# A GRU, a state-space scan, attention and a feed-forward block: input groups, decays, 1/rms and skip terms in another order

### What is the reference?

```python
# x: (32, 32, 256), cond: (32, 256); B, T, D = 32, 32, 256
def cell(h, x_t):                       # GRU, T = 32 steps in sequence
    i_r, i_z, i_n = split(x_t @ W_ih + b_ih); h_r, h_z, h_n = split(h @ W_hh + b_hh)
    r, z = sigmoid(i_r + h_r), sigmoid(i_z + h_z)
    return (1 - z) * tanh(i_n + r * h_n) + z * h
u = scan(cell, cond, x)
delta = softplus(u @ W_delta @ W_dt + b_dt)            # state-space part, 16 states
h[t] = exp(-delta * exp(A_log)) * h[t-1] + delta * (u @ W_B) * u
x = x + einsum(h, u @ W_C) + u * D                     # D: the skip term
scale, shift = split(cond @ W_emb + b_emb)
xn = x * rsqrt(mean(x * x) + 1e-6) * g_norm * (1 + scale) + shift
q, k, v = heads(xn @ W_qkv)                            # 16 heads of 16
q, k = rms_norm(q, g_q), rms_norm(k, g_k)
o = softmax(q @ k.T / 4) @ v; z = o + o @ W_out
hid = layer_norm(gelu(silu(ternary_linear(z, w1, b1))))
return x + ternary_linear(hid, w2, b2)
```

### What does the change do?

Input group 1 moves from step 0 to step 1, group 2 from step 1 to step 4. In steps that have both, ScalarE does the decays before the copy of the step bias. Chunk seven's softplus work is split over steps 28 and 29. The skip terms of the last three chunks move from GpSimd to ScalarE, `du` of the last chunk from VectorE to GpSimd, and the activation table load ahead of the last two decays. The squares for 1/rms are taken in two parts. q and k are computed from `xm` = x2T times the modulation; the factor 1/rms and the shift's part, now a product of 4 columns per block instead of 128, are applied to them afterwards on VectorE. Some filling matmuls are moved or dropped.

```diff
-        INPUT_GATES = {0: 1, 1: 2, 5: 3}
+        INPUT_GATES = {1: 1, 4: 2, 5: 3}
...
-        PARTS = {CHUNKS[k][1] + 2: k for k in range(THIRD)} | {28: THIRD, 31: SECOND}
+        PARTS = {CHUNKS[k][1] + 2: k for k in range(THIRD)} | {31: SECOND}
...
             def in_rows(s):
 
-                return s == 0 or s - 1 in ENDS or s - 1 in INPUT_GATES or s - 1 in (STEP_WEIGHT, MODULATION)
+                return s < GROUPS or s - 1 in ENDS or s == 6 or s - 1 in (STEP_WEIGHT, MODULATION)
...
-                elif u == 2:
-                    pe.wait_ge(scan_ready[SECOND], nth(SECOND, Q, Q))
                 for q in range(Q):
                     if u < 2 * Q:
-                        pe.matmul(qk_columns(u), qk_weight(q, u), shift[:, q], start=(q == 0 and u % 2 == 0), stop=False,
-                                  skip_group_check=True)
+                        pe.matmul(shift_of(u), qk_weight(q, u), all_b(shift[:, q])[:, :, 0], start=(q == 0), stop=(q == Q - 1), skip_group_check=True)
...
+            def half_of_qk(half):
+
+                for q in range(Q):
+                    pe.wait_ge(scaled_ready, q + 1)
+                    for u in (2 * half, 2 * half + 1):
+                        mm = pe.matmul(qk_columns(u), qk_weight(q, u), xm[:, q], start=(q == 0 and u % 2 == 0), stop=(q == Q - 1), skip_group_check=True)
+                mm.then_inc(raw_psum, 1)
...
-            for u in (0, 1, 4):
+            for u in range(2 * Q + 1):
                 shift_part(u)
             pe.wait_ge(modT_ready, 1)
             pe.wait_ge(du_ready[LAST], nth(LAST, 1, 1))
-            keep_clock(SPARE_5, 3)
+            keep_clock(SPARE_5, 6)
             pe.wait_ge(fed_ready[LAST], nth(LAST, Q, Q))
             keep_clock(SPARE_5, 3)
-            for u in (2, 3):
-                shift_part(u)
...
-            pe.wait_ge(sq_ready, 1)
+            pe.wait_ge(sq_ready, 2)
...
+            for half in range(Q):
+                half_of_qk(half)
             pe.wait_ge(vT_ready[LAST], nth(LAST, 1, 1))
...
-            keep_clock(R_BANK, 3)
-
-            for u in range(2 * Q):
-                if u == 0:
-                    pe.wait_ge(xn_ready, 1)
-                for q in range(Q):
-                    mm = pe.matmul(qk_columns(u), qk_weight(q, u), xn[:, q], start=False, stop=(q == Q - 1),
-                                   skip_group_check=True)
-                if u % 2 == 1:
-                    mm.then_inc(raw_psum, 1)
...
+            def squares(part):
+
+                act.wait_ge(x2_ready, (FOURTH + 1, len(CHUNKS))[part])
+                at = (slice(0, EARLY), slice(EARLY, T))[part]
+                act.activation(sq[:].rearrange("p q (b t) -> p q b t", b=BL)[:, :, :, at], x2T[:, :, :, at], ACT.Square).then_inc(sq_ready, 1)
+
+            def skip_slices(k):
+
+                t0, t1 = CHUNKS[k]
+                act.wait_ge(x2_ready, k - 1)
+                act.wait_ge(h_ready, t1)
+                for q in range(Q):
+                    term = act.activation(slices(k)[:, N, q], hidden_all(k)[:, q], ACT.Identity, scale=cols[:, D_SKIP + q:D_SKIP + q + 1])
+                term.then_inc(skip_ready[k], 1)
+                act.activation(slices(k)[:, N + 1], xT[:, :, t0:t1].rearrange("p q t b -> p q b t"), ACT.Copy).then_inc(skip_ready[k], 1)
...
             for s in range(T):
                 gates(s)
-                if s in TAKE_STEPS:
-                    act.wait_ge(vT_ready[TAKE_STEPS[s]], nth(TAKE_STEPS[s], 1, 1))
-                    set_step_bias()
...
                 if s in DECAYS:
                     decays(DECAYS[s])
+                if s in TAKE_STEPS:
+                    act.wait_ge(vT_ready[TAKE_STEPS[s]], nth(TAKE_STEPS[s], 1, 1))
+                    set_step_bias()
...
+                if s == MAGNITUDES_THIRD:
+                    magnitudes(THIRD)
+                if s == MAGNITUDES_THIRD + 1:
+                    exponentials(THIRD)
...
+            skip_slices(THIRD)
             parts_of_step(LAST)
             scale_modulation()
             sign(3)
+            act.preload_act_table_set("natural_log_exp_and_others")
             decays(SECOND)
             decays(LAST)
-            act.preload_act_table_set("natural_log_exp_and_others")
-            for i in (4, 5):
-                weight_sum(i)
-
-            act.wait_ge(x2_ready, len(CHUNKS))
-            act.activation(sq[:], x2T[:].rearrange("p q b t -> p q (b t)"), ACT.Square).then_inc(sq_ready, 1)
+            skip_slices(SECOND)
+            skip_slices(LAST)
+            weight_sum(4)
+            squares(0)
+            weight_sum(5)
+            squares(1)
...
-            inputs(dve, LAST)
...
             for q in range(Q):
-                dve.tensor_tensor(all_b(xn[:, q]), x2T[:, q], mod[:, q].unsqueeze(2).broadcast_to([P, BL, T]), ALU.mult).then_inc(xm_ready, 1)
+                dve.tensor_tensor(all_b(xm[:, q]), x2T[:, q], mod[:, q].unsqueeze(2).broadcast_to([P, BL, T]), ALU.mult).then_inc(scaled_ready, 1)
             dve.wait_ge(rstd_ready, 1)
-            dve.wait_ge(xm_ready, Q)
-            dve.tensor_tensor(xn[:], xn[:], rstd[:].unsqueeze(1).broadcast_to([P, Q, TOK]), ALU.mult).then_inc(xn_ready, 1)
+            for half in range(Q):
+                dve.wait_ge(raw_psum, half + 1)
+                dve.tensor_tensor(raw[:, half], banks[:, 2 + half, 0:2 * TOK].rearrange("p (u c) -> p u c", u=2),
+                                  rstd[:].unsqueeze(1).broadcast_to([P, 2, TOK]), ALU.mult).then_inc(scaled_ready, 1)
+                dve.wait_ge(scaled_ready, Q + 2 * half + 1)
+                by_token = raw[:, half].rearrange("p u (b t) -> p (u b) t", b=BL)
+                dve.tensor_tensor(by_token, by_token, banks[:, 2, D + 2 * half * BL:D + 2 * (half + 1) * BL].unsqueeze(2).broadcast_to([P, 2 * BL, T]),
+                                  ALU.add).then_inc(scaled_ready, 1)
+            dve.tensor_tensor(xn[:], xm[:], rstd[:].unsqueeze(1).broadcast_to([P, Q, TOK]), ALU.mult).then_inc(xn_ready, 1)
...
             fed_states(SECOND)
-            skip_slices(THIRD)
+            inputs(pool, LAST)
             add_halves(THIRD)
-            skip_slices(SECOND)
             carry(pool, LAST)
```

More of the change, by code:

```diff
@@ L162, in build @@
         rstd = sb("rstd", [P, TOK])
+        xm = sb("xm", [P, Q, TOK])
+        raw = sb("raw", [P, 2, Q, TOK])
         xn = sb("xn", [P, Q, TOK])
@@ L244, in build @@
         sq_ready, ssq_psum, ln_ready, rstd_ready = sem("sq_ready"), sem("ssq_psum"), sem("ln_ready"), sem("rstd_ready")
-        xm_ready, xn_ready = sem("xm_ready"), sem("xn_ready")
+        scaled_ready, xn_ready = sem("scaled_ready"), sem("xn_ready")
         raw_psum, usq_ready, ums_psum, uln_ready = sem("raw_psum"), sem("usq_ready"), sem("ums_psum"), sem("uln_ready")
@@ L365, in ternary_weight, with shift_of @@
             return (w1i[:].rearrange("p q c -> p (q c)"), w2i[:].rearrange("p q c -> p (q c)"))[w]
+        def shift_of(u):
+            return banks[:, 2, D + u * BL:D + (u + 1) * BL]
         def all_b(tile):
@@ L370, in build @@
         FILL_FROM, SCAN_END_0 = 2, 10
+        EARLY = CHUNKS[FOURTH][1]
         STEP_WEIGHT = 2
-        INPUT_GATES = {0: 1, 1: 2, 5: 3}
+        INPUT_GATES = {1: 1, 4: 2, 5: 3}
         MEAN_WEIGHT, TAKE_MEAN = 20, 20
@@ L379, in build @@
         SHIFT_ACT = 29
+        MAGNITUDES_THIRD = 28
         SOFTPLUS = {CHUNKS[k][1] + 4: k for k in range(THIRD)} | {30: THIRD}
-        PARTS = {CHUNKS[k][1] + 2: k for k in range(THIRD)} | {28: THIRD, 31: SECOND}
+        PARTS = {CHUNKS[k][1] + 2: k for k in range(THIRD)} | {31: SECOND}
         DECAYS = {CHUNKS[k][1] + 5: k for k in range(THIRD)} | {31: THIRD}
@@ L737, in _ @@
                           stop=True).then_inc(ums_psum, 1)
+            pe.wait_ge(xn_ready, 1)
             for q in range(Q):
@@ L837, in parts_of_step, with magnitudes @@
             def parts_of_step(k):
+                magnitudes(k)
+                exponentials(k)
+            def magnitudes(k):
                 n = Q * columns(k)
@@ L847, in parts_of_step, with exponentials @@
                                ACT.Relu).then_inc(vrelu_ready[k], 1)
+            def exponentials(k):
+                n = Q * columns(k)
                 act.wait_ge(vabs_ready[k], nth(k, 1, 1))
@@ L945, in _ @@
             for u in range(2):
-                act.wait_ge(raw_psum, u + 1)
-                act.activation(sq_u[:, u], banks[:, 2 + u, 0:Q * TOK].rearrange("p (q c) -> p q c", q=Q), ACT.Square).then_inc(usq_ready, 1)
+                act.wait_ge(scaled_ready, Q + 2 * u + 2)
+                act.activation(sq_u[:, u], raw[:, u], ACT.Square).then_inc(usq_ready, 1)
             for u in range(2):
@@ L1176, in _ @@
             for half in range(Q):
-                raw = banks[:, 2 + half, 0:2 * TOK].rearrange("p (u c) -> p u c", u=2)
                 dve.wait_ge(urs_ready, half + 1)
```

(5 more changed lines are left out.)

### Where does the old version spend its time?

How to read it: one execution, slowest core, us unless ns; L and a number is a source line. 1 busy time by engine, 2 the same in 40 slices (tenths; PEclk the granted TensorE clock), 3 DMA queues, 4 the chain that set the end, 5 groups by cost and what they waited for, 6 DMA issues and landing times.

```text
span 129.5 us, 6449 instructions; the slowest of 8 cores (125.2 to 129.5 us)
## 1 busy us (share of the span) xinstructions
PE 105.4 (81%) x2665; PEld 71.0 (55%) x2665; DVE 90.0 (70%) x290; ACT 67.3 (52%) x271; POOL 63.4 (49%) x124
## 2 busy tenths in 40 slices
PE   6963799898989889898889897839986979659671
PEld 6921556665766676667666665526644845413130
DVE  1033145657688788888898897989985097679981
ACT  3002026466674765666637768656714566139740
POOL 6000400005557659488799899798891007311120
PEclk9999779999999999999999999985699999999999
DMA  2895010123223241231321401105788500000001
GB/s 25 221 280 157 12 31 14 48 61 93 51 82 89 53 132 51 73 102 43 106 69 48 146 24 47 45 8 168 197 229 273 148 3 0 5 8 0 0 0 41
DMA packets 10338, 10.30 MB, mean 80 GB/s; under 512 B 2754, under 2 KB 9410, under 8 KB 10308
## 3 DMA queue, kind: packets, MB, share of 16 engines
q1 hardware_dynamic: 10308, 9.88, 27.5%
HBM read 9.68 MB, written 0.19 MB: 76 GB/s over the span
## 4 chain that ended last, share of the span: by engine, by line
DVE 38%; PE 20%; issue 10%; POOL 10%; ACT 9%; DMA 7%; SPq 3%; DVEq 1%; POOLq 0%
DMA ident<-in_ident 7%; PE banks L589 6%; DVE state L1078 5%; DVE units L1021 4%; DVE n_pre L1014 4%; DVE rn L1011 4%; ACT n_tanh L830 3%; DVE soft L1064 3%; DVE x2T L1096 2%; POOL fed L415 2%; POOL read L432 2%; PE banks L547 2%; PE banks L538 2%; POOL rate L399 2%; PE banks L663 2%
## 5 line engine op out<-in xcount | busy, mean ns | idle before, releaser
L589 PE MATMUL banks<-w_hh,units 128*4 128x64 f32 x1536 | 28.4, 222 | 7.6 <-DVE units L1028 5.7
L589 PEld LDWEIGHTS banks<-w_hh,units 128*4 128x4 f32 x1536 | 22.0, 88 | 15.4 <-DVE units L1028 12.4
L822 ACT ACTIVATE r_tanh<-banks 128x64 f32<-128x64 f32 x32 | 7.1, 223 | 27.3 <-PE banks L589 27.1
L554 PE MATMUL banks<-gi,ident 128*128 128x64 f32 (+1 forms) x108 | 19.2, 295 | 0.2 <-ACT r_tanh L822 0.2
L663 PE MATMUL banks<-w1i,ident_b 128*128 128x512 bf16 x62 | 16.2, 394 | 3.2 <-DVE h_pre L1267 1.2
L432 POOL TENSOR_TENSOR read<-state,bc_all 128x256 f32<-128x256 f32 (+1 forms) x16 | 13.2, 825 | 8.7 <-DVE state L1078 8.5
L399 POOL TENSOR_TENSOR rate<-soft,a_pos 128x512 f32<-128x512 f32 (+1 forms) x7 | 8.9, 1277 | 17.1 <-DVE soft L1064 17.1
L554 PEld LDWEIGHTS banks<-gi,ident 128*128 128x128 f32 x108 | 14.7, 189 | 4.2 <-issue 0.4
L1011 DVE SCALAR_TENSOR_TENSOR rn<-r_tanh,banks 128x64 f32<-128x64 f32 x32 | 6.9, 216 | 9.1 <-ACT r_tanh L822 4.8
L415 POOL TENSOR_TENSOR fed<-du,bc_all 128x256 f32<-128x256 f32 (+1 forms) x16 | 12.8, 826 | 0.3 <-POOL du L408 0.2
L1021 DVE STREAM_TRANSPOSE units<-n_tanh 128x64 f32<-128x64 f32 x32 | 9.4, 294 | 4.4 <-ACT n_tanh L830 1.3
(11 more groups left out here) (173 smaller groups left out, 182.9 us busy)
## 6 DMA issues: line engine op xcount, KB each, us to landing
w_raw<-in_w SPq DMA_DIRECT2D x16, 128.0 KB, 3.5
bc_all<-bc_rows SPq DMA_DIRECT2D x12, 128.0 KB
w_ih<-in_w_ih SPq DMA_DIRECT2D x1, 768.0 KB, 5.8
w_hh<-in_w_hh SPq DMA_DIRECT2D x3, 256.0 KB, 8.3
w_qkv<-in_w_qkv SPq DMA_DIRECT2D x6, 128.0 KB, 3.2
w_emb<-in_w_emb SPq DMA_DIRECT2D x4, 128.0 KB, 3.3
b_all<-in_b SPq DMA_DIRECT2D x1, 512.0 KB, 4.2
ln_g_all<-in_ln_g SPq DMA_DIRECT2D x1, 512.0 KB, 4.2
```

Source lines behind the costliest of these rows:

```text
L554: return pe.matmul(banks[:, bank, 0:c1 - c0], ident[:, t0:t0 + P], gi[:, s // GROUP, c0:c1], start=True, stop=False, skip_group_check=True)
L589: mm = pe.matmul(banks[32 * j:32 * j + BL, bank, 0:GATE], h_of(s, q), w_hh[:, gate, q, j], start=False, stop=(q == Q - 1), skip_group_chec ...
```

### How long did it take before?

| | us |
|---|---|
| time before, median of 2 runs | 130.03 (129.84 to 130.21) |
| profiled execution, its own time | 131.53 |
| its span, slowest core (core 5) | 129.5 |
| spans of the eight cores | 125.2 to 129.5 |
| PE / PEld busy | 105.4 / 71.0 |
| DVE busy | 90.0 |
| ACT busy | 67.3 |
| POOL busy | 63.4 |
| chain that ended last, share by engine | DVE 38%, PE 20%, issue 10%, POOL 10%, ACT 9%, DMA 7% |

### What was predicted before the run?

One chain through the recurrence (TensorE gate matmuls, ScalarE tanh, VectorE scan) was taken to bound the kernel. Terms 2.3 + 0.8 + 0.25 + 0.25 + 0.4 = 4.0 us, taken as 3.7: 126.3 us, range 125.0 to 127.9.

### Did it help?

The edit saved 0.85% of the run time.

The changed kernel takes 129.68 us (median of 43 runs, 128.08 to 131.19), the kernel before 130.76 us (42 runs, 129.19 to 132.40). The ratio is 0.9915, 95% interval 0.9894 to 0.9936: about 1.1 us faster, where 3.7 us were forecast. The range, 125.0 to 127.9, missed it. The ratios of this document leave out executions in which one die (four cores) ran over 1% longer at a lower clock, or which took over 1.5% more than the fastest of their kernel; the profiled execution of the kernel before, 131.53 us, is one of these.

A forecast was written before the change was run, and what follows sets the result against it.

The forecast's parts named there:

- the input groups' term: First steps: with group 1 one step later, steps 1 and 2 start earlier, saving 2.4 to 3.0 us; net 2.3 us.
- group 2 at step 4: Recurrence, step 4: the input group moved there costs about 0.3 us, set against the saving in the first steps.
- Decays ahead of the bias copy: Recurrence, once per chunk: VectorE's scan no longer waits behind the 0.24 us bias copy; five chunks, 0.8 us.
- the split softplus work: Recurrence: splitting chunk seven's softplus work gives another 0.25 us.
- The tail up to the last sum: Tail: taking du (0.62 us) from VectorE saves only about 0.25 us, as GpSimd is free for it late.
- 1/rms behind q and k: Tail: 2.05 us of matmuls no longer wait for 1/rms, but VectorE gains two passes over each half; about 0.3 us.
- the shorter last square: Tail, squares for 1/rms: a shorter last square saves 0.1 us.
- The skip terms on ScalarE: Tail: the skip terms fit into ScalarE's idle time.
- q and k would run at half clock: Tail, way to a slower kernel: fewer filling matmuls halve the clock there, adding 2.05 us; slower overall given 0.03.

### Why was the prediction wrong?

The direction was right. The size was not: 3.7 us were forecast and 1.1 us measured (129.68 against 130.76 us, ratio 0.9915, interval 0.9894 to 0.9936). The gain came from the recurrence (0.7 us in the mean over the cores) and from computing q and k ahead of 1/rms (0.6 us). Two things account for the difference: the input groups' term was taken from one core and was mis-sized, and the change made TensorE late with the squares, which the sum did not hold.

**The input groups (forecast 2.3 us): the step that failed most.** The prediction took its saving from the wait for a load, and from the gate matmuls of step 2 starting at 18.59 us, on core 5. That was the slowest core of an execution of 131.53 us, against a median of 130.76. There steps 1 to 6 took 17.08 us; on cores 2 and 4 they took 14.1 us, since the load was there in time, and those could gain nothing. With the groups moved, steps 1 to 6 take 15.36 us in the mean instead of 15.45: the first period (from one scan of the GRU's state to the next) falls from 3.60 to 2.76 us, but the second grows from 2.42 to 2.69 and the fifth from 2.16 to 2.63. The groups' matmuls are only moved, and with the groups put back in the changed kernel the periods and the sum of 15.45 return. In the time the move is worth more, because it helps the slowest core: moved alone, the groups gave 0.85 us (ratio 0.9935, 0.9891 to 0.9979), with the slowest core 0.5 us faster in the mean of the runs and the average core 0.1 us; put back in the changed kernel, they cost about 0.5 us (0.9954 against 0.9915). No trace shows a smaller worst case for certain: it is 15.85 us in the changed kernel instead of 17.08, but 18.42 us with the groups moved alone. Two costs ate into the saving. In place of the wait for the load, TensorE paused behind step 0 for nothing that the profile names, 0.36 to 1.20 us on the eight cores of the changed kernel and 1.98 us on one core with the groups moved alone. And group 2 at step 4 costs 0.45 us (a period of 2.61 instead of 2.16), not 0.3.

**Decays ahead of the bias copy, and the split softplus work (forecast 0.8 and 0.25 us): right in kind, somewhat less in size.** The forecast counted five chunks; four steps gained, from 2.30 to 2.36 us in the mean down to 2.16 to 2.20, together 0.6 us. The step of the first chunk, at 2.17 us, had nothing to lose. The step with the split softplus work went from 2.37 to 2.16 us. The 25 later periods together are 0.71 us shorter in the mean.

**The tail up to the last sum (forecast 0.25 us): the size came out**, 12.48 to 12.27 us. No run separates the move of `du` from the other edits of this stretch.

**1/rms behind q and k (forecast 0.3 us, and 0.1 us from the shorter last square): right in kind, under-sized.** From the squares' matmul to the first logits 5.80 us pass instead of 6.38. Where TensorE was in time, the squares' matmul starts 0.36 us after the last sum instead of 0.50. The skip terms on ScalarE cost nothing that the trace shows: the last square starts 0.04 us after its sum ends.

**TensorE late with the squares (not in the sum): 0.7 us in the mean, 1.3 us on the worst core.** The squares' matmul started 0.50 us after the last sum before the change on all cores; after it, 1.45 to 1.83 us on five cores and 0.36 on three. TensorE was at half clock for 9.0 us in the mean around this stretch instead of 4.3. Fifteen filling matmuls, three of them new, stood in front of the squares, and four to ten of them, by core, ran at half clock, 0.43 us apart instead of 0.22. From the squares on the work is one chain of nearly the same length on every core (25.0 us from the first logits to the end), so the delay goes to the end. The cause of the longer half clock is the width of the shift's products: with 128 columns in place of 4, and all the filling kept, it was 4.3 us again, no filling matmul ran at half clock, and the squares waited 0.36 us on every core (ratio 0.9866, 0.9808 to 0.9923). With the 4-column products at their old place and the old filling it stayed at 9.4 us. That is shown in the traces; in the time these kernels do not come apart (0.9866 and 0.9892, overlapping intervals). The prediction did name the clock, but in the wrong place: it feared that q and k would run at half clock for want of filling. That is what happened only when all filling before the squares was taken away (3.62 us instead of 1.95, ratio 0.9964); in the change itself the clock was back for q and k on all cores, and the price was the queue ahead of them.

Forecast and measured by stage, in means over the cores: of the sum of 4.0 us the groups gave 0.1 instead of 2.3, the recurrence 0.7 instead of 1.05, the tail 0.2 instead of 0.25, and q, k and 1/rms 0.6 instead of 0.4; the late squares took 0.7. Another 0.2 us came from the first state, which was complete earlier though no edit lies ahead of it. That makes 1.1 us. It matches the measured 1.1 us of the slowest core partly by luck: in single executions the slowest core changes, and between these two it gained 2.2 us. How the parts divide on the slowest core of each run stays open; so does what the pause in the first steps waits for.

### What carries over to other kernels?

A wait for a load in the first microseconds was here a property of one core in one execution (steps 1 to 6 took 14.1 to 17.1 us by core): read such a wait on all cores before it enters a sum, and look where the moved work goes. When matmuls are narrowed to save work, look at what the granted clock does behind them; work that looks free at full clock, filling above all, became a queue at half clock here, with an instruction of the path at its end. Filling bought the clock (half clock lasted 15.4 us without it, 9.0 with it) and cost the queue, so both have to be read: the granted clock by stretch, and whether the first useful matmul behind the filling still carries a wait.

### What did the runs show of the hardware?

- TensorE can count as busy all the time and stay at half clock: on core 3 of the changed kernel 2.00 of 2.00 us, with weight loads 1.91 of 2.00, at a clock of 0.50, during sixteen 128x4 products. Sixteen 128x4 products took 3.41 us at half clock, and sixteen 128x128 products 3.67 (1.85 and 1.82) on a core that was at half clock for most of them. At full clock eight took 0.95 and 1.05 us (128x4 with the narrow products at their old place, core 0; 128x128 with the wide ones at the new place, core 5): the narrow form saved next to nothing here, where the weights are loaded for each.
- The time at half clock behind the recurrence differs by core in the same execution (0 to 6.8 us before, 6.8 to 10.2 after), and one core of the kernel with 128 columns shows no half clock in its whole span.
- In the first steps TensorE of the changed kernel pauses at the same instruction on all cores, behind the fifth of sixteen presets, for 0.36 to 1.20 us, and for up to 1.98 us with the groups moved alone. On nine of the 40 cores of the five other kernels with the groups moved there is no such pause over 0.25 us. The Trainium skill, "Runtime: NRT & Kernel Launch", "Instruction fetch mechanics", says that each sequencer drives a DMA queue of its own to fetch the next page of instructions while it executes the current one. A fetch that is late while the loads fill the queues would fit the fixed place; no run here shows it.
